# An output stage with a third output buffer, fully written-out loads, and a shorter chain of batch statistics

## What was changed

Three things change. (1) The output stage gets a third output buffer, made of the memory of `hsum` and `scratch`, which have become one tile, `work`. (2) The stage counts strips from 0 to 111. SyncE's part is written out for all strips, with gate and x1 load issued when the addition of the strip is done; the other engines loop over bodies of 42 strips (14 before). For strips 0 and 1 VectorE adds x1 before it makes the next u, and TensorE transposes four pieces before it broadcasts the next gate. Gate and x1 loads count on separate semaphores. (3) In the statistics, the factors are multiplied out ahead of time (`gains`), the Newton step takes three instructions and not four, the two parameter updates are one, and the second half of the first strip's u is made after the chain and not before it.

```diff
-        hsum = sb("hsum", [P, SP])
+        work = sb("work", [P, NJ * SP])
+        hsum = work[:, 0:SP]
...
-        scratch = sb("scratch", [P, 4 * TP], fp16)
+        scratch = work[:, SP:2 * SP].bitcast(fp16)
...
+                nc.vector.tensor_scalar(gains[:, :, 0:NJ], par[:, :, NJ:2 * NJ], 1.0 / (NB * HW), None, ALU.mult
+                                        ).then_inc(gains_made, 1)
+                dve.wait_ge(gains_made, 1)
+                nc.vector.tensor_tensor(gains[:, :, NJ:2 * NJ], gains[:, :, 0:NJ], par[:, :, NJ:2 * NJ], ALU.mult
+                                        ).then_inc(gains_made, 1)
...
-                for j in range(NJ):
+
+                def first_strip(j):
                     nc.vector.scalar_tensor_tensor(
                         quarters(xc[0][:, j, :]), slot_quarters(0, j), curs[:, 1, j:j + 1],
                         gate_quarters(gate_ps3[0]), ALU.add, ALU.mult).then_inc(first_u, 1)
+
+                first_strip(0)
...
-                steps(nc.vector.tensor_tensor(wsum[:, :, 0:NJ], bnsum[:, :, 0:NJ], scales, ALU.mult))
-                steps(nc.vector.tensor_tensor(wsum[:, :, NJ:2 * NJ], bnsum[:, :, NJ:2 * NJ], scales, ALU.mult))
-                steps(nc.vector.tensor_tensor(wsum[:, :, NJ:2 * NJ], wsum[:, :, NJ:2 * NJ], scales, ALU.mult))
+                steps(nc.vector.tensor_tensor(wsum[:, :, :], bnsum[:, :, :], gains, ALU.mult))
...
-                steps(nc.vector.tensor_scalar(bn[:, 0:2, :], bn[:, 0:2, :], count, None, ALU.mult))
...
-                steps(nc.vector.tensor_tensor(t, t, rs, ALU.mult))
-                steps(nc.vector.tensor_scalar(t, t, -0.5, 1.5, ALU.mult, ALU.add))
-                steps(nc.vector.tensor_tensor(rs, rs, t, ALU.mult))
+                steps(nc.vector.scalar_tensor_tensor(t, t, -0.5, rs, ALU.mult, ALU.mult))
+                steps(nc.vector.scalar_tensor_tensor(rs, t, 1.5, rs, ALU.add, ALU.mult))
...
-                for j in range(NJ):
-                    steps(nc.vector.tensor_scalar(par[:, :, NJ + j], par[:, :, NJ + j], scale[:, j:j + 1],
-                                                  None, ALU.mult))
+                steps(nc.vector.tensor_tensor(par[:, :, NJ:2 * NJ], par[:, :, NJ:2 * NJ],
+                                              bn[:, 6:7, :].broadcast_to([P, NB, NJ]), ALU.mult))
+                nc.vector.tensor_copy(curs[:, 0:1, :], par[:, NB - 1:NB, :]).then_inc(cur_made4, 1)
+                first_strip(1)
...
-        outs = [stage[:, b * NJ * SP:(b + 1) * NJ * SP].rearrange("p (t c) -> p t c", c=C) for b in range(2)]
+        outs = [*(stage[:, b * NJ * SP:(b + 1) * NJ * SP] for b in range(2)), work[:, :]]
+        NO = len(outs)
+        outs = [t.rearrange("p (t c) -> p t c", c=C) for t in outs]
...
+        TOTAL = NB * NS
+        BODY = 3 * NN
+        LOOPS = (TOTAL - 2 * NN) // BODY
...
+                for m in range(TOTAL):
+                    sp.wait_ge(x2_made, 2 * (m + 1) + X4)
+                    if m + NS < TOTAL:
+                        load_gate(sp, gates4, ((m + NS) // NS - 1) % NB, m % NS)
+                    if m + NS < TOTAL:
+                        fetch(m + NS)
+                    sp.wait_ge(staged, (m + 1) * TG + E4)
+                    sp.dma_start(out_strips[(m // NS - 2) % NB, m % NS * SP:(m % NS + 1) * SP, :].rearrange("(p t) c -> p t c", t=NT),
+                                 outs[m % NO][:, :, :]).then_inc(written[m % NO], 16)
...
+                        early = m < 2
+                        more = m + 2 < TOTAL
+                        if not early and more:
+                            spread(it, m + 2)
...
+                            if early and k == 3:
+                                spread(it, m + 2)
...
-                        act.wait_ge(written[n % 2], it * (16 * NS) + 16 * (n // 2) + W4)
+                        act.wait_ge(written[m % NO], count(it, m, 16, NO) + W4)
...
+                        early = m < 2
+                        if not early and m + 1 < TOTAL:
+                            make_u(it, m + 1)
...
+                        if early:
+                            make_u(it, m + 1)
```

More of the change, by code:

```diff
@@ L122, in binary_conv_then_gated_ssm_block @@
                 for b in range(2)]
-        scratch = sb("scratch", [P, 4 * TP], fp16)
+        assert 2 * TP == SP
+        scratch = work[:, SP:2 * SP].bitcast(fp16)
         packed = [scratch[:, 2 * b * TP:2 * (b + 1) * TP].bitcast(i32) for b in range(2)]
@@ L1588, in binary_conv_then_gated_ssm_block @@
         bn = sb("bn", [P, 12, NJ])
+        assert 2 * NJ * NCNT == NB * 2 * NJ
+        gains = pair_counts[:, :, :, :].rearrange("p j a k -> p (j a k)").rearrange("p (b k) -> p b k", k=2 * NJ)
+        gains_made = sem("gains_made")
+        cur_made4 = sem("cur_made4")
         arrived3 = [sem(f"arrived3_{s}") for s in range(NS)]
@@ L1793, in _ @@
                 dve.wait_ge(reduced3, 4)
-                count = 1.0 / (NB * HW)
-                scales = par[:, :, NJ:2 * NJ]
-                steps(nc.vector.tensor_tensor(wsum[:, :, 0:NJ], bnsum[:, :, 0:NJ], scales, ALU.mult))
-                steps(nc.vector.tensor_tensor(wsum[:, :, NJ:2 * NJ], bnsum[:, :, NJ:2 * NJ], scales, ALU.mult))
-                steps(nc.vector.tensor_tensor(wsum[:, :, NJ:2 * NJ], wsum[:, :, NJ:2 * NJ], scales, ALU.mult))
+                dve.wait_ge(gains_made, 2)
+                steps(nc.vector.tensor_tensor(wsum[:, :, :], bnsum[:, :, :], gains, ALU.mult))
                 steps(nc.vector.tensor_reduce(bn[:, 0:2, :].rearrange("p a j -> p (a j)"),
@@ L1845, in _ @@
                 broadcast_gate(gate_ps3[0], 0).then_inc(spread3, 1)
-        outs = [stage[:, b * NJ * SP:(b + 1) * NJ * SP].rearrange("p (t c) -> p t c", c=C) for b in range(2)]
+        outs = [*(stage[:, b * NJ * SP:(b + 1) * NJ * SP] for b in range(2)), work[:, :]]
+        NO = len(outs)
+        outs = [t.rearrange("p (t c) -> p t c", c=C) for t in outs]
         arrived4 = [sem(f"arrived4_{s}") for s in range(NS)]
+        gates4, G4 = arrived3, 32 * NB
         spread4 = sem("spread4")
-        cur_made4 = sem("cur_made4")
         u_made4 = sem("u_made4")
@@ L1858, in binary_conv_then_gated_ssm_block @@
         staged = sem("staged")
-        written = [sem(f"written{b}") for b in range(2)]
+        written = [sem(f"written{b}") for b in range(NO)]
         gate_ps4 = banks(psum[:, 0:2048], BW)
@@ L1866, in binary_conv_then_gated_ssm_block, with passes, count @@
         assert 2 * (x2_at + NJ * SP) <= NJ * HP * WP
[L1868 to L1874, removed]
+        TOTAL = NB * NS
+        BODY = 3 * NN
+        LOOPS = (TOTAL - 2 * NN) // BODY
+        assert 2 * NN + LOOPS * BODY == TOTAL and BODY % NO == 0 and BODY % (2 * NS) == 0
+        def passes(eng, step):
+            step(0, 0, NN)
+            with eng.Fori(0, LOOPS) as it:
+                step(it, NN, BODY)
+            step(0, TOTAL - NN, NN)
+        def count(it, m, each, per=1):
+            return it * (each * (BODY // per)) + each * (m // per)
         with nc.Block() as block:
@@ L1879, in _ @@
                 for s in range(NS):
[L1880 to L1898, removed]
+                    sp.sem_inc(arrived4[s], 16)
+                def fetch(m):
+                    sp.dma_start(slots[m % NS], x1_d[(m // NS - 2) % NB, :, 2 * (m % NS):2 * (m % NS) + 2, :, :]
+                                 ).then_inc(arrived4[m % NS], 16)
@@ L1900, in _, with spread @@
+                for b in range(NO):
+                    sp.wait_ge(written[b], 16 * turns(b, NO, TOTAL) + W4)
             @block.tensor
             def _(pe):
[L1902 to L1905, removed]
+                def spread(it, m):
+                    pe.wait_ge(gates4[m % NS], count(it, m, 16, NS) + G4)
+                    pe.wait_ge(u_made4, count(it, m, NJ))
+                    broadcast_gate(gate_ps4, m % NS).then_inc(spread4, 1)
@@ L1909, in _, with step @@
                 spread(0, 1)
[L1911 to L1915, removed]
+                def step(it, m0, n):
+                    for m in range(m0, m0 + n):
+                        early = m < 2
+                        more = m + 2 < TOTAL
+                        if not early and more:
+                            spread(it, m + 2)
+                        pe.wait_ge(x2_made, count(it, m, NJ) + NJ + X4)
                         for k in range(TG):
                             if k != 3:
-                                pe.wait_ge(staged, it * (NN * TG) + n * TG + (k if k > 3 else k + 1))
+                                pe.wait_ge(staged, count(it, m, TG) + (k if k > 3 else k + 1))
                             for v in range(2):
                                 for j in range(NJ):
-                                    block_in = x2[n % 2][:, j, :].rearrange("c (p t) -> c t p", t=NT)[:, 2 * k + v, :]
+                                    block_in = x2[m % 2][:, j, :].rearrange("c (p t) -> c t p", t=NT)[:, 2 * k + v, :]
```

(54 more changed lines are left out.)

## What the kernel has to compute

```python
# layer 0: x1 = x + depthwise 3x3 convolution of sign(group_norm(x))
x = x + _L0_conv_ref(_gn(x), L0_conv_kernel)
# layer 1, on v = group_norm(x1)
xc = v * ca_gate                                  # gate per image and channel
ma = xc * sigmoid(y)                              # y: a scan over the pixels of an image
sa = xc * sigmoid(s)                              # s: a 7x7 convolution of channel mean and max
x2 = ma + sa                                      # = xc * (gate per pixel)
mean = jnp.mean(x2, axis=(0, 1, 2))
var = jnp.var(x2, axis=(0, 1, 2))
out = relu((x2 - mean) * lax.rsqrt(var + EPS) * bn_gamma + bn_beta)
x = x1 + out
```

## Where the time went without the edit

| | |
|---|---|
| median of 3 runs | 3306.16 us (3304.51 to 3307.22) |
| the profiled execution, its time | 3311.36 us |
| the profiled execution, its span | 3309.6 us |
| busy over the span: VectorE (DVE), ScalarE (ACT), TensorE (PE) | 90%, 82%, 77% |
| HBM read and written | 805.14 MB and 420.17 MB |
| queue of all loads and stores, share of 16 DMA engines | 92.0% |
| the chain that ended last, stores of the output | 20% of the span |
| store of an output strip, issue to landing, median | 13.5 us |

### Profiler output for the unedited kernel

The page is one execution under the profiler, slowest core; times in us unless marked ns, Lnnn a source line. Parts: engine busy times, 40 slices in busy tenths (PEclk is TensorE's granted clock), DMA queues, the critical chain, the costliest instruction groups (busy, mean ns, idle before and its releaser), DMA issues. The chain is left out here.

```text
span 3309.6 us, 50798 instructions
## 1 busy us (share of the span) xinstructions
PE 2563.5 (77%) x17105; PEld 1643.5 (50%) x17105; DVE 2972.7 (90%) x4060; ACT 2702.1 (82%) x3772; POOL 57.2 (2%) x111
## 2 busy tenths in 40 slices
PE   7899999999999999999886333333567777677776
PEld 5566666666666666665442000000455555555555
DVE  8789999999998999989986999999999998899997
ACT  6888888888888888888773888888788888788887
POOL 3000000000000000000001100000000000000000
PEclk8999999999999999999997555555786777777777
DMA  8899999999999999999846799998799999999997
GB/s 301 325 373 409 379 367 371 373 404 385 373 368 373 395 396 373 368 369 363 313 121 164 325 421 421 419 419 346 301 429 428 429 427 414 414 420 421 423 421 303
DMA packets 199057, 1227.99 MB, mean 371 GB/s; under 512 B 29792, under 2 KB 38936, under 8 KB 157644
## 3 DMA queue, kind: packets, MB, share of 16 engines
q1 hardware_dynamic: 195884, 1223.41, 92.0%
q0 software_dynamic: 2976, 2.00, 0.3%
HBM read 805.14 MB, written 420.17 MB: 370 GB/s over the span
## 5 line engine op out<-in xcount | busy, mean ns | idle before, releaser
L1447 PE MATMUL psum<-signs,taps 128*128 128x448 f16 x4032 | 857.0, 355 | 41.7 <-DVE signs L1076 32.8
L1566 PE MATMUL psum<-signs,picked 12*128 12x448 bf16 x896 | 328.7, 510 | 340.6 <-DMA signs<-gate_scratch 271.4
L1447 PEld LDWEIGHTS psum<-signs,taps 128*128 128x128 f16 x4032 | 385.1, 98 | 368.7 <-DVE signs L1076 52.7
L1958 ACT ACTIVATE stage<-psum 128x512 f32<-128x512 f32 x784 | 407.8, 613 | 167.8 <-DMA out_dram<-stage 139.3
L1978 DVE SCALAR_TENSOR_TENSOR xc<-xt,curs,psum 128x1792 f32<-128x1792 f32 x222 | 452.1, 2078 | 80.6 <-PE psum L1566 77.6
L839 ACT ACTIVATE xt<-psum 128x896 f32<-128x896 f32 x416 | 378.3, 911 | 144.1 <-PE psum L1345 129.5
L1770 DVE SCALAR_TENSOR_TENSOR xc<-xt,curs,psum 128x1792 f32<-128x1792 f32 x224 | 455.7, 2078 | 33.6 <-PE psum L1566 32.6
L1704 ACT ACTIVATE xc<-xc 128x1792 f32<-128x1792 f32 x224 | 380.0, 1697 | 95.4 <-DVE xc L1770 95.4
L1127 DVE CUSTOM_DVE_ANT_0 xt<-scratch,xt 128x896 f32<-128x896 int8 x416 | 436.0, 1085 | 14.5 <-ACT scratch L847 14.5
L1345 PE MATMUL psum<-ident,stage 128*128 128x128 f32 x3066 | 411.3, 276 | 21.8 <-POOL over_c L797 6.5
L1946 ACT ACTIVATE xc<-xc,bn,curs 128x1792 f32<-128x1792 f32 x224 | 411.2, 1900 | 7.6 <-DVE xc L1978 4.2
(11 more groups left out here) (222 smaller groups left out, 2819.9 us busy)
## 6 DMA issues: line engine op xcount, KB each, us to landing
xt<-x_scratch SPq DMA_DIRECT2D x210, 1792.0 KB
out_dram<-stage SPq DMA_DIRECT2D x112, 1792.0 KB, 13.5
stage<-x_dram SPq DMA_DIRECT2D x219, 896.0 KB, 9.8
xc<-x_scratch SPq DMA_DIRECT2D x210, 896.0 KB, 9.2
x_scratch<-xt SPq DMA_DIRECT2D x208, 896.0 KB, 9.2
x_scratch<-last_unit SPq DMA_DIRECT2D x16, 896.0 KB, 9.6
signs<-ssm_scratch SPq DMA_DIRECT2D x14, 448.0 KB, 4.7
xc<-ssm_scratch SPq DMA_DIRECT2D x14, 448.0 KB, 4.8
```

Source lines behind the costliest of these rows:

```text
L1447: return nc.tensor.matmul(turn[h % 2][:, b * 512:b * 512 + HB], taps[:, j, t, :], signs[:, j, r:r + RT // 2, dw:dw + W], start=t == 0, sto ...
L1566: last = nc.tensor.matmul(dst[:, b, :], picked[:, b * P:(b + 1) * P], gate_rows[:, s * BW:(s + 1) * BW], start=True, stop=True)
L1958: nc.scalar.activation(outs[n % 2][:, 2 * k:2 * k + 2, :].rearrange("p t c -> p (t c)"), out_ps[k % 4], ACT.Identity).then_inc(staged, 1)
```

## Expected

The prediction took full DMA engines, moving 428 GB/s, to bound the output stage. Its gains 8.6 + 2 + 1 + 2.5 = 14 us, less 1 us, gave 3306 - 13 = 3293 us, range 3286 to 3302.

## Measured

Change in run time: -0.38%.

| | before | after |
|---|---|---|
| median of 7 runs | 3307.22 us | 3292.34 us |
| ratio after / before | | 0.9962, 95% interval 0.995 to 0.9975 |
| span of the profiled execution | 3309.6 us | 3290.6 us |
| ScalarE waiting for a store of the output stage | 139.3 us | 113.7 us |
| store of an output strip, issue to landing, median | 13.5 us | 22.0 us |

The ratio is that of the mean times of the fast runs, without one slow run of the kernel before at 3354.37 us, so it is not the quotient of the two medians. The 139.3 and 113.7 us are from the list of waits of the output stage (after: 76.2 us for buffers in `stage` and 37.5 us for `work`).

A forecast was written before the change was run, and what follows sets the result against it.

The forecast's parts named there:

- the lead: Output stage: a third buffer lets computation run one strip further ahead of the writes, at 0.55 us gained per strip.
- The middle does not get faster: Middle of the output stage: same bytes through full DMA engines at 428 GB/s, so no gain expected there.
- The tail: Last seven strips, nothing left to load: would start one load-and-store pair, 8.6 us, earlier, after some 16 strips.
- 1 us off: Deduction from the 14 us sum, as the computation's extra strip ahead of the writes may not be complete.
- The halts at the beginning of the tail: VectorE's halts of 2.67 and 0.41 us as the last seven strips begin would mostly go: 2 us.
- The chain of statistics: At the start: it loses four or five steps of about 0.2 us, gaining 1 us.
- The new order of strips 0 and 1: Start of output stage: transposing strip 0 before strip 2's broadcast brings the first store some 1.5 us forward; 2.5 with hole.
- a hole: Behind the first store of the output stage: a gap of about 1 us would be closed.
- The other side: Output stage: deeper queue of mixed reads and writes lowers the rate; 3% would cost 27 us, ending at 3320; slower: 0.05.

## Looking back

### Why the prediction was right

The main cause of the measured outcome, 3307.22 us before and 3292.34 us after, is the lead that the third output buffer gives: the computation stands one more strip ahead of the stores when the last input slot is freed, and the last load is issued that much earlier. With the buffer taken away alone the kernel took 3298.83 us, with it 3292.34 us; in the traces the stretch from the first store to the last load took 893.4 to 894.4 us in three kernels that had two buffers' depth up to the end, and 883.8 and 883.9 us in two that had three buffers throughout. With the buffer's depth allowed for the last 38 strips only, the kernel took 3292.78 us, as fast as with it throughout; with it for the first 24 strips only, 3302.06 us. So what counts is how far ahead the computation stands when the last slot is freed, not how long the buffer was in use. With the old statistics chain and the old order of strips 0 and 1 in both, two buffers took 3304.41 us and three 3294.71. From the start of the first strip's u to the end, which leaves out the scatter of the stages ahead, the buffer is worth 10.0 and 10.7 us in these two pairs of traces. The direct sign of the lead is the store: 13.5 us from issue to landing with two buffers, 22.0 with three, 8.5 us or one pair (a load and a store) more.

Point by point:

- *The middle does not get faster.* It held for the buffer, though the rates seem to say otherwise: behind 2740 us they were 408 to 428 GB/s before and 426 to 430 after. A buffer comes free when the last of the 16 DMA engines has finished its part of the store. From strip 40 to strip 104 this took 557.3 us with three buffers and 558.2 us with two and all else of the change kept, 8.7 us a strip in both. The trace of the kernel before took 562.8 us there; the 4 us more are not the buffer's, and what they are stays open. The reason that the prediction gave (full engines, the same bytes) was coarser than what happens: the slowest engine sets the pace, the others run ahead.
- *The tail (what follows the last load) starts one pair of a load and a store, 8.6 us, earlier, after some 16 strips of catching up.* It held. The stretch from the first store to the last load became 9.5 to 10.65 us shorter by the buffer. 8.7 us of that are the pair; the remainder is of the size of the halt described below. VectorE ran almost without halts for 120 us longer, 14 strips.
- *1 us off, as the lead may not be complete.* It was complete: from strip 21 on ScalarE's first copy began 0.1 us after the store three strips back had landed, so from there on even the third buffer was waited for.
- *The halts at the beginning of the tail (2.67 and 0.41 us) go, 2 us.* This term missed. With three buffers VectorE still halts behind the last load, for 1.52, 1.14 and 1.18 us. Each time it waits for TensorE to broadcast the next gate, and behind that stands ScalarE, which still waits 1.0 to 1.6 us a strip for stores that the queue owes. The tail took 66.65 us with three buffers and 66.08 us with two (all else of the change kept), so the buffer gained nothing in it. Against the kernel before (69.28 us) the tail is 2.63 us shorter, but 1.8 us of that are the landing of its last store.
- *The chain of statistics, 1 us.* It held: first load 1.23 us earlier, in steps of 0.16 to 0.27 us as before.
- *The new order of strips 0 and 1, 2.5 us.* The first store came another 1.73 us earlier (1.5 us foretold); the 1 us from closing a hole behind it didn't show: from the first store to the last load it took 883.90 us with the old statistics chain and the old order put back, against 883.76 us with the full change. With both put back the kernel took 3294.71 us, 2.4 us more than the full change; the executions of the two overlap, and only the traces, 3.6 us apart from the first strip's u to the end, show that the start's gain lasts.
- *The other side: a deeper queue of mixed reads and writes lowers the rate.* It didn't happen in the changed kernel. Yet a neighbouring case did cost time: with the depth cut from three to two at strip 84, the kernel took 3322.42 us, 24 us more than with two buffers throughout.

That the sum came so close is in part luck, as errors cancelled: 3 us too much (the tail's halts 2, the hole 1), against 1 to 2 us too little for the buffer and the 1 us taken off for a lead that was complete. The change also made the loop bodies three times as long, and TensorE's one jump back then took 5.9 us instead of 0.2. The prediction did not see this halt. With two buffers' depth it left the DMA engines at 0.96 of their share for 20 us (378 GB/s), with three at 1.00 (426 GB/s). So part of what the buffer is worth in this kernel is that it covers a cost of the same change.

The Trainium skill, page "Perfetto Trace Analysis", section "Optimization Strategy", says that a gap that keeps recurring on the engine that should be saturated can point to too few buffers. Here the recurring gap was ScalarE's, which was not the limit: it waited 139.3 us for stores before and still 113.7 us after, and the buffer brought about 10 us, the shift of the last load.

What stays open: why the last DMA engine is slower than the others, whether it is the same one throughout, and what exactly holds it a strip behind once the queue was cut. Between the kernel before and the one with two buffers and the old start, 2.3 us by the medians and 4.7 us in the traces were not resolved either. They would belong to the loads and stores that SyncE issues from written-out code, to their order, or to chance.

### What to carry to other kernels

- A buffer added to a stage that is bound by transfers is worth once what it shifts, here one load and one store (8.7 us). Here a stretch with another limit followed, in which the owed transfers could be made good; a stage without one was not run. It isn't worth the sum of the waits that it seems to end (139.3 us).
- Look for when the last input is issued: the work behind it is nearly fixed (65.7 to 69.3 us in all eight traces), so the end moves with that moment. An increase in mean GB/s isn't a gain until the slowest engine shows it.
- Longer loop bodies can cost a halt at a jump back (6 us here with bodies of 42 strips); look at the branch instructions of the new trace before they are declared free.
- Compare stretches between two events of the same stage, and not only whole times: the stages ahead, with the same code, ended up to 4 us apart from one execution to the next.

### What the runs showed of the hardware

- A store of 1.8 MB is not one event. With a full queue the 16 engines finished their parts 7 us apart with two stores in flight and 15.5 us apart with three; at strip 16 to 23 they were still 3 to 5 us apart. From strip 72 on, in kernels whose queue was not cut late, the last engine came 2 to 6 us behind the 15th.
- Making the queue shallower in mid-stage can be worse than never having had the depth: 9.93 us a strip with the depth cut from three stores to two at strip 84 (engines 14 us apart), 8.70 us with the same cut at strip 24 (engines 3 us apart).
- A loop over a body of 42 strips halted TensorE's sequencer for 5.9 to 6.4 us at the jump back, a body of 14 strips for 0.2 us. In the output stage the trace has 60 transfers of instructions with the long bodies and 19 with the short ones; that the halt is a wait for code is likely, but no run shows it.
